# Six weight splits moved into the first feed-forward chunk, routing constants set earlier, and a tail in halves

**Profile.** One profiled execution on the slowest core, in us unless ns is written; L12 is line 12 of the kernel. 1 busy time (PEld: TensorE's weight loads), 2 busy tenths in 40 slices (PEclk: granted clock), 3 DMA queues, 4 the chain that ended last, 5 costly groups with the idle time before them and its releaser, 6 DMA issues.

```text
span 558.7 us, 11765 instructions
## 1 busy us (share of the span) xinstructions
PE 518.4 (93%) x3801; PEld 393.0 (70%) x3801; DVE 405.0 (72%) x1093; ACT 340.2 (61%) x605; POOL 340.9 (61%) x433
## 2 busy tenths in 40 slices
PE   7888889998999999998888988989899999999996
PEld 6666566777888888886555655555678888888884
DVE  4678688586787787676777887988377686776663
ACT  3777666665556555654657677666755655555553
POOL 5888683698777877675412142141488775766663
PEclk9999899999999999999689999999999999999999
DMA  7487760652543233337423434110333453364340
GB/s 184 131 268 226 237 208 3 98 133 77 116 127 121 87 124 110 94 114 244 152 83 126 134 109 143 54 38 2 97 98 110 102 144 122 91 146 119 110 135 19
DMA packets 48549, 67.60 MB, mean 121 GB/s; under 512 B 6625, under 2 KB 18930, under 8 KB 48498
## 3 DMA queue, kind: packets, MB, share of 16 engines
q1 hardware_dynamic: 45392, 66.47, 40.8%
q10 hardware_dynamic: 3106, 0.48, 0.5%
HBM read 53.56 MB, written 13.37 MB: 120 GB/s over the span
## 4 chain that ended last, share of the span: by engine, by line
PE 65%; ACT 11%; DVE 8%; POOL 8%; issue 5%; DMA 3%; SPq 1%; POOLq 0%; ACTq 0%; DVEq 0%
PE bank L993 16%; PE bank L995 15%; PE bank L994 15%; ACT PT L877 5%; PE bank L1170 4%; PE bank L1115 4%; DVE PT L1534 2%; POOL KS L737 2%; PE bank L1147 2%; DVE MEXP L1551 2%; POOL WL L668 1%; DMA head_rows<-PHI 1%; POOL XN L617 1%; PE bank L1094 1%; PE bank L1231 1%
## 5 line engine op out<-in xcount | busy, mean ns | idle before, releaser
L737 POOL TENSOR_TENSOR KS<-PT,QS 128x512 fp32r<-128x512 f32 x144 | 185.7, 1291 | 85.9 <-ACT QS L973 80.2
L968 ACT ACTIVATE bank<-bank 128x512 f32<-128x512 f32 x128 | 74.6, 583 | 103.7 <-PE bank L995 103.2
L1648 DVE TENSOR_TENSOR PT<-CS,bank 128x512 f32<-128x512 f32 x128 | 87.7, 685 | 58.4 <-PE bank L995 56.2
L993 PE MATMUL bank<-XH,WH 128*128 128x512 f32 (+1 forms) x288 | 114.8, 399 | 0.0
L995 PE MATMUL bank<-XH,WL 128*128 128x512 f32 (+1 forms) x288 | 112.3, 390 | 0.0
L994 PE MATMUL bank<-XL,WH 128*128 128x512 f32 (+1 forms) x288 | 112.2, 390 | 0.0
L1551 DVE TENSOR_REDUCE MEXP<-bank 128x4 f32<-128x1024 f32 x64 | 78.3, 1223 | 22.7 <-PE bank L1115 22.0
L1653 DVE TENSOR_TENSOR PT<-PT,bank 128x512 f32<-128x512 f32 x128 | 88.1, 688 | 8.6 <-ACT bank L968 0.8
L973 ACT ACTIVATE QS<-PT 128x512 fp32r<-128x512 f32 x144 | 90.0, 625 | 5.7 <-DVE PT L1653 5.2
L877 ACT ACTIVATE PT<-bank 128x1024 f32<-128x1024 f32 x64 | 65.5, 1025 | 38.6 <-PE bank L1147 38.1
L1170 PE MATMUL bank<-PT,V 128*32 128x256 f32 (+1 forms) x1024 | 64.9, 373 | 0.8 <-ACT OTS L891 0.4
(11 more groups left out here) (198 smaller groups left out, 796.5 us busy)
## 6 DMA issues: line engine op xcount, KB each, us to landing
CS<-combine_rows SPq DMA_DIRECT2D x128, 256.0 KB, 3.2
head_rows<-HP SPq DMA_DIRECT2D x28, 256.0 KB, 3.0
QS<-head_rows SPq DMA_DIRECT2D x28, 256.0 KB, 2.7
KS<-head_rows SPq DMA_DIRECT2D x28, 256.0 KB, 3.2
head_rows<-PHI SPq DMA_DIRECT2D x14, 256.0 KB, 3.6
out_dram<-X SPq DMA_DIRECT2D x4, 256.0 KB, 3.6
stage<-in_L_ffn_gate_w_dram SPq DMA_DIRECT2D x5, 192.0 KB, 3.8
stage<-in_L_ffn_up_w_dram SPq DMA_DIRECT2D x5, 192.0 KB, 3.8
```

The costliest lines, as they stand in the source:

```text
L737: pool.tensor_tensor(GL[:, (u - 1) % 3, :], GG[:, (u - 1) % 3, :], GH[:, (u - 1) % 3, :].bitcast(f32), ALU.subtract).then_inc(F.gl, 1)
L968: act.activation(TH[:, u, :] if u < SHARED else G[u % 3][:, :], G[u % 3][:, :], ACT.Silu).then_inc(F.th, 1)
L993: pe.matmul(out, wh, vh, start=start, stop=False)
L1648: dve.tensor_tensor(ab, CS[:, e % CBUFS, :], U[u % 3][:, :], ALU.mult).then_inc(F.b, 1)
```

**Old kernel.**

| what | value |
|---|---|
| time, median of 3 runs (lowest to highest) | 559.94 us (556.33 to 562.1) |
| the profiled execution: time, span | 560.6 us, 558.7 us |
| TensorE matmul busy | 518.4 us (93%) |
| VectorE busy | 405.0 us (72%) |
| GpSimd busy | 340.9 us (61%) |
| ScalarE busy | 340.2 us (61%) |
| granted TensorE clock, mean | 0.98 |
| the chain that ended last | PE 65%, ACT 11%, DVE 8%, POOL 8%, issue 5%, DMA 3% |

**Computes.**

```
x = x + linear_attention(layernorm(x))   # 16 heads of 8, causal: phi(q) . cumulative phi(k) v / sum, phi = elu + 1
x = x + ffn(layernorm(x))
x = x + softmax_attention(layernorm(x))  # 16 heads of 8, 256 keys per sequence
x = x + ffn(layernorm(x))                # the same weights as the first ffn

def ffn(x):
    # router: sigmoid(x @ router_w.T), the best 2 of 4 groups, the best 4 experts, weights normalised, times 2.5
    # 16 experts of (gate, up, down), 128 x 128 each, all computed, and combined by the routing weights
    routed = sum_e combine[:, e] * ((silu(x @ gate_w[e]) * (x @ up_w[e])) @ down_w[e])
    # a shared expert with 256 hidden features, computed as two units of 128
    return routed + (silu(x @ sh_gate_w) * (x @ sh_up_w)) @ sh_down_w
```

**Change tried.** Three of the 18 weights were split in units 8, 10 and 12 of the first feed-forward chunk, and the others in slots of the first attention. Now six are split in units of that chunk: those of units 2, 4 and 6 get their low half from VectorE, with a semaphore of its own, and those of units 8, 10 and 12 from GpSimd. Slots 16, 17 and 17 lose a split. The order of the pieces changes, and the last piece is loaded after the rows of the last chunk. The routing constants (memsets of GpSimd) are set in slot 8 instead of slot 18. After the last unit of the kernel, VectorE computes the last low half instead of GpSimd; the down matmuls of the last two units take their two products with GH first and only the third waits for GL; the copy of Y, the transposes, the addition and the store are done in two halves of 256 columns.

```diff
--- before.py
+++ after.py
@@ -84,6 +84,7 @@
         self.yt = sem(prefix + "yt")
         self.e1 = sem(prefix + "e1")
         self.res = sem(prefix + "res")
+        self.last_low = sem(prefix + "last_low")
 
 
 def hybrid_block(nc, ins, out):
@@ -254,6 +255,7 @@
         s_raw = [sem(f"pieces_loaded{p}") for p in range(2)]
         s_wh = sem("piece_high_done")
         s_wl = sem("piece_low_done")
+        s_wd = sem("piece_low_done_by_vector")
         s_id = sem("ident_done")
         s_pc = sem("pool_constants_done")
         s_wt = sem("weights_transposed")
@@ -305,10 +307,11 @@
         ITEMS = SLOTS * CHUNKS
         PAIRS = ITEMS // 2
 
-        LOADED = [0, 1, 2, 3, 5, 4]
+        LOADED = [0, 1, 2, 5, 3, 4]
         WEIGHT_ORDER = [UPP * p + i for p in LOADED for i in range(UPP)]
-        PIECE_SLOTS = [9, 9, 10, 10, 11, 11, 14, 15, 16, 16, 17, 17, 24, 24, 25]
-        PIECE_UNITS = {8: 15, 10: 16, 12: 17}
+        PIECE_SLOTS = [9, 9, 10, 10, 11, 11, 14, 15, 16, 24, 24, 25]
+        PIECE_UNITS = {2: 12, 4: 13, 6: 14, 8: 15, 10: 16, 12: 17}
+        POOL_PIECES = len(PIECE_SLOTS) + UPP
 
         POOL_ROUTE_SLOTS = [{23: (0,), 26: (2,), 28: (3,), 30: (5,), 32: (7,)},
                             {27: (0,), 28: (2,), 29: (3,), 31: (5,), 32: (7,)}]
@@ -469,19 +472,24 @@
             piece(0)
             piece(1)
             constant_rows()
-            for c in range(1, CHUNKS):
-                first_rows(c)
-                if c < CHUNKS - 1:
-                    piece(2 * c)
-                    piece(2 * c + 1)
+            first_rows(1)
+            piece(2)
+            piece(3)
+            first_rows(2)
+            piece(4)
+            first_rows(3)
+            piece(5)
             for c in range(CHUNKS):
                 rows(0, c)
             for c in range(CHUNKS):
                 spread_rows(c)
             for c in range(CHUNKS):
                 rows(1, c)
-            store(CHUNKS - 1)
-            sp.wait_ge(s_out, 16 * CHUNKS)
+            for h in range(2):
+                t = (CHUNKS - 1) * CT + h * CT // 2
+                sp.wait_ge(FF[1].res, CHUNKS + h)
+                sp.dma_start(out_tiles[:, t:t + CT // 2, :], X[:, t:t + CT // 2, :]).then_inc(s_out, 16)
+            sp.wait_ge(s_out, 16 * (CHUNKS + 1))
 
 
         @block.gpsimd
@@ -696,7 +704,7 @@
                         late_ones()
                     if n == 7:
                         qk_low()
-                    if n == 18:
+                    if n == 8:
                         route_constants()
                     if n == 2:
                         constant_rows()
@@ -730,13 +738,13 @@
             def unit(k, c, u, cur, prev, more):
                 F = FF[k]
                 n = c * UNITS + u
-                if cur if u >= 1 else prev:
+                if cur if u >= 1 else prev and (k == 0 or cur):
                     pool.wait_ge(F.gh, n)
                     if u >= 4 or prev:
                         pool.wait_ge(F.d, n - 3)
                     pool.tensor_tensor(GL[:, (u - 1) % 3, :], GG[:, (u - 1) % 3, :],
                                        GH[:, (u - 1) % 3, :].bitcast(f32), ALU.subtract).then_inc(F.gl, 1)
-                if k == 0 and cur and not prev and u in PIECE_UNITS:
+                if k == 0 and cur and not prev and PIECE_UNITS.get(u, 0) >= POOL_PIECES:
                     low_weight(PIECE_UNITS[u])
                 if prev and u == 12 and k == 0:
                     norm_pool(LN[2], c - 1)
@@ -835,7 +843,7 @@
             def high_weight(q):
 
                 m = q // UPP
-                act.wait_ge(s_raw[m % 2], 48 * (m // 2 + 1 + (LOADED[m] == PIECES - 1)))
+                act.wait_ge(s_raw[m % 2], 48 * (m // 2 + 1 + (PIECES - 1 in LOADED[m % 2:m + 1:2])))
                 act.activation(three_of(WH[:, WEIGHT_ORDER[q], :, :]), three_of(stage[:, m % 2, q % UPP, :, :]),
                                ACT.Copy).then_inc(s_wh, 1)
 
@@ -975,7 +983,12 @@
                     high_weight(PIECE_UNITS[u])
                 if prev and u == 2:
                     act.wait_ge(F.d, UNITS * c)
-                    act.activation(OTT[:, :], Y[:, :], ACT.Copy).then_inc(F.yt, 1)
+                    if k == 1 and not cur:
+                        for h in range(2):
+                            half = slice(h * CHUNK // 2, (h + 1) * CHUNK // 2)
+                            act.activation(OTT[:, half], Y[:, half], ACT.Copy).then_inc(F.yt, 1)
+                    else:
+                        act.activation(OTT[:, :], Y[:, :], ACT.Copy).then_inc(F.yt, 1)
                 if prev and u == 16 and k == 0:
                     halves(LN[2], c - 1)
                 if k == 0 and cur and prev and not more and u in (7, 9):
@@ -1297,6 +1310,14 @@
                     i = pe.transpose(bank[0:EXPERTS, P * t:P * (t + 1)], C[:, t, :], ident[:, :])
                 i.then_inc(A.e5, 1)
 
+            def late_weight(w):
+
+                q = WEIGHT_ORDER.index(w)
+                if q < POOL_PIECES:
+                    pe.wait_ge(s_wd, q - len(PIECE_SLOTS) + 1)
+                else:
+                    pe.wait_ge(s_wl, q - UPP + 1)
+
             def unit(k, c, u, cur, prev, more):
                 F, A, L = FF[k], AT[k], LN[2 * k + 1]
                 n = c * UNITS + u
@@ -1321,7 +1342,7 @@
                     vh, vl = ch(XH, c, CHUNK), ch(XL, c, CHUNK)
                     w = weights_of(u)
                     if k == 0 and not prev and w in WEIGHT_ORDER[len(PIECE_SLOTS):]:
-                        pe.wait_ge(s_wl, WEIGHT_ORDER.index(w) + 1)
+                        late_weight(w)
                     if u >= 3 or prev:
                         pe.wait_ge(F.gg, n - 2)
                     three(G[u % 3][:, :], WH[:, w, 0, :], WL[:, w, 0, :], vh, vl).then_inc(F.g, 1)
@@ -1331,19 +1352,35 @@
                 if cur if u >= 3 else prev:
                     du = (u - 3) % UNITS
                     w = weights_of(du)
-                    pe.wait_ge(F.gl, n - 2)
-                    if du == 0 and prev:
-                        pe.wait_ge(F.yt, c)
-                    if du == 0 and not prev and k == 1:
-                        pe.wait_ge(A.q2, ITEMS)
-                    if du == 0 and not prev and k == 0:
-                        pe.wait_ge(A.th, CHUNKS - 1)
-                    three(Y[:, :], WH[:, w, 2, :], WL[:, w, 2, :], GH[:, du % 3, :], GL[:, du % 3, :],
-                          start=(du == 0), stop=(du == UNITS - 1)).then_inc(F.d, 1)
+                    if k == 1 and not cur and u:
+                        pe.wait_ge(F.gh, n - 2)
+                        pe.matmul(Y[:, :], WH[:, w, 2, :], GH[:, du % 3, :], start=False, stop=False)
+                        pe.matmul(Y[:, :], WL[:, w, 2, :], GH[:, du % 3, :], start=False, stop=False)
+                        if du == UNITS - 1:
+                            pe.wait_ge(F.last_low, 1)
+                        else:
+                            pe.wait_ge(F.gl, n - 2)
+                        pe.matmul(Y[:, :], WH[:, w, 2, :], GL[:, du % 3, :], start=False,
+                                  stop=(du == UNITS - 1)).then_inc(F.d, 1)
+                    else:
+                        pe.wait_ge(F.gl, n - 2)
+                        if du == 0 and prev:
+                            pe.wait_ge(F.yt, c)
+                        if du == 0 and not prev and k == 1:
+                            pe.wait_ge(A.q2, ITEMS)
+                        if du == 0 and not prev and k == 0:
+                            pe.wait_ge(A.th, CHUNKS - 1)
+                        three(Y[:, :], WH[:, w, 2, :], WL[:, w, 2, :], GH[:, du % 3, :], GL[:, du % 3, :],
+                              start=(du == 0), stop=(du == UNITS - 1)).then_inc(F.d, 1)
                 if prev and u == 4:
                     pe.wait_ge(F.yt, c)
                     for t in range(CT):
-                        i = pe.transpose(TP[:, P * t:P * (t + 1)], OTT[:, P * t:P * (t + 1)], ident[:, :])
+                        half = 2 * t // CT if k == 1 and not cur else 0
+                        if half and t == CT // 2:
+                            i.then_inc(F.e1, 1)
+                            pe.wait_ge(F.yt, c + 1)
+                        i = pe.transpose((BANK[0] if half else TP)[:, P * t:P * (t + 1)], OTT[:, P * t:P * (t + 1)],
+                                         ident[:, :])
                     i.then_inc(F.e1, 1)
                 if prev and u == 15 and k == 0:
                     pe.wait_ge(LN[2].xn, 2 * c)
@@ -1651,7 +1688,25 @@
                         if u >= 3 or prev:
                             dve.wait_ge(F.gl, n - 2)
                         dve.tensor_tensor(gg, ab, G[u % 3][:, :], ALU.mult).then_inc(F.gg, 1)
-                if prev and u == 5:
+                if k == 0 and cur and not prev and u in PIECE_UNITS and PIECE_UNITS[u] < POOL_PIECES:
+                    q = PIECE_UNITS[u]
+                    w = WEIGHT_ORDER[q]
+                    dve.wait_ge(s_wh, q + 1)
```

(15 more changed lines are left out.)

**Predicted.** TensorE was taken to set the pace around each of the three places changed. The terms -1.5 - 0.8 + 0.5 - 1.8 = -3.6 us led from 559.9 to 556.3 us, range 552.8 to 559.3.

**Effect.** Run time stayed within half a per cent, down by 0.41%.

| what | before | after |
|---|---|---|
| median of 20 runs | 559.76 us | 557.26 us |
| lowest to highest | 556.33 to 563.36 us | 553.78 to 565.38 us |
| profiled execution: time, span | 560.6 us, 558.7 us | 559.11 us, 557.4 us |
| mean granted TensorE clock of the profiled execution | 0.98 | 0.975 |
| ratio after to before | | 0.9959 (0.9939 to 0.9979) |

The kernel is faster by 0.4%: 2.3 us of 559.8 us, with an interval of 1.2 to 3.4 us. The forecast was 3.6 us.

What follows compares the result with a forecast made beforehand.

Steps and rivals of the forecast that it cites:

- The wait for XN: First attention, at 61.76: TensorE no longer stands still 1.52 us until GpSimd has scaled XN; 1.5 us counted as gained.
- The low clock behind the wait: First attention, value matmuls after XN: of 1.6 us or so lost at low clock, 0.8 us counted as gained.
- The first feed-forward chunk: VectorE's three added subtractions, the first waiting for ScalarE's high half, start a product over 1 us late; 0.5 us lost.
- The tail: After the last unit: VectorE's low half 1.1 us, overlapping halves about 0.5 us, earlier store 0.2 us; 1.8 us gained.
- The constants to slot 8: GpSimd's routing constants leave the path ahead of XN's scaling, 0.9 of 3.8 us removed; at slot 8 they cost nothing.
- The strongest way to slower: VectorE's waits delay products of units 3, 5 and 7, GpSimd's backlog grows some 4 us, attention's gain lost: 562 us.

**Why the direction was right and the sum too large.**

The main cause of the measured 2.3 us (ratio 0.9959, 0.9939 to 0.9979) is two separate savings on TensorE's path. The tail alone, put on the kernel before, gave 1.7 us, read from the trace and again at equal clock (-1.7 +- 0.4 us; equal clock means that differences in the mean granted clock are taken out with the fitted 0.37 us for each 0.001 of it). The moved splits alone, with the constants moved and the tail as before, gave 1.4 +- 0.4 us at equal clock: TensorE no longer waits for GpSimd's scaling of XN at about 60 us, less 0.6 us lost in the feed-forward chunk. Together they are 3.1 us, and the whole change measured -2.9 +- 0.35 us at equal clock.

That 2.9 us and the 2.3 us differ by the clock, as far as can be told: the 20 runs of the kernel before behind the 2.3 us were on average 1.2 us faster than the 58 later ones, which by the same slope would be a mean clock 0.003 higher (an estimate, as their clock is not on record).

The forecast had four terms: -1.5 us for the wait in the first attention, -0.8 us for the low clock behind it, +0.5 us in the first feed-forward chunk and -1.8 us in the tail, together -3.6 us. Without the clock they are -2.8 us, against -2.9 +- 0.35 us measured at equal clock. That this fits so well is in part luck, as the first and the third term below show.

- **The wait for XN (-1.5 us): right in mechanism, and near the most that it gives.** GpSimd had four low halves and the constants ahead of the scaling. With three halves gone (six splits now sit in the feed-forward chunk, but three of them stood there before), the statistics set its start, as forecast, and XN is ready at 59.3 us. In three executions with XN late, TensorE's transposes of it started at 61.76, 61.61 and 61.60 us (the second with five dummy products in the wait). With the splits moved they started at 60.12 us in the changed kernel and at 60.16, 60.95 and 61.06 us in three variants of it. In the two that started last, the matmuls that wait for a transfer of head rows started at 57.88 and 58.00 us instead of 57.06 and 57.11 us, and the last of them was 0.5 us late from before 50 us. With XN late, idle time of 1.3 to 1.5 us behind that wait could have taken up such a delay; now it shows. So this term is 0.5 to 1.6 us. Whether the new order of the loads makes that transfer late more often is not shown.
- **The low clock behind the wait (-0.8 us): the step that the runs don't bear out.** The profile before lost 1.6 us at 1.2 GHz behind the idle 1.52 us, and the forecast took half of it as something that would come back. With the tail alone changed, a program that is the same up to there, TensorE waited 1.29 us in the same place and kept 2.4 GHz, and its value matmuls took 0.86 us instead of 1.51 us. So such a wait isn't followed by low clock every time, and one profile had been taken for the rule. The changed kernel's mean clock is 0.9806 over 20 runs, against 0.9793 over 58 of the kernel before; the difference is worth 0.5 +- 1.3 us. With the wait filled by dummy products (five or twelve, 24 runs) it was 0.9806 as well, 0.5 +- 1.6 us. No gain of clock is shown, and one of 0.8 us is not excluded. What sets off the low clock at 62 us in that one execution stays open.
- Low clock also moves about elsewhere. The changed kernel's profile loses 2.9 us in the second attention, which the change doesn't touch, to stretches at 1.2 GHz that the profile before had in other places; its granted clock was 0.77 from 330 to 345 us. The kernel before with five dummy products in the first attention had 0.77 there too, and the kernel before itself 1.00.
- The Trainium skill, "TensorE: Matmul & The Clock Gate", section "What's actually happening", says that how many matmuls run at the low clock at the start of a kernel can differ between its runs. The traces here show a difference between executions in the middle of a kernel: the same sixteen matmuls took 1.51 us in one and 0.86 us in the next.
- **The first feed-forward chunk (+0.5 us): the size right (0.6 us), the reason wrong.** The forecast had the product behind VectorE's first split start over 1 us late, waiting for ScalarE's high half. ScalarE had it done at 102.92 us, 1.3 us before VectorE took it up, and the product started 3.15 us earlier than before, in step with everything around it. The loss is on GpSimd: one small product took 0.60 us instead of 0.31 us and the scaling of XN 1.89 us instead of 1.57 us, each while VectorE ran a subtraction with both operands in SBUF. With those subtractions cut from 384 to 16 columns, and the waits left in place, they took 0.28 and 1.58 us and the lead of 3.1 us was kept. All three profiles with the full subtractions show the longer durations and the loss, and all five others neither. GpSimd has no slack there, so both delays reach TensorE's wait for the routing weights. The times of that cut kernel don't show the 0.6 us back (0.2 +- 0.5 us slower than the changed kernel at equal clock); why stays open.
- The Trainium skill, "SBUF — State Buffer", section "Who interferes with whom", has this rule: a VectorE instruction with two SBUF inputs and a GpSimd instruction that reads SBUF share one read port, and the one that comes second is blocked. The trace agrees from both sides: VectorE's three equal subtractions took 0.91 and 0.77 us where a large GpSimd instruction (128x512) was already running, and 0.56 us where only one of 128x4 was ending.
- **The tail (-1.8 us): right at 1.7 us.** ScalarE's wait for the last down matmuls fell from 2.40 to 1.32 us, 1.1 us as forecast, and the halves of copy, transposes, addition and store together gave 0.6 us where 0.7 us was expected.
- **The constants to slot 8: counted as needed, and not.** The forecast took them as part of the 3.8 us to be removed. With them back in slot 18 the scaling started at 57.68 us against 57.74 us, and GpSimd still waited 0.58 us for the statistics. That kernel was 0.6 +- 0.5 us slower than the changed one at equal clock. It was in its profile that the head rows came late (1.44 us of waiting), and whether the edit has to do with it stays open.
- The strongest way to slower, that VectorE's waits would delay three units and make GpSimd's backlog grow by 4 us, didn't come: all three high halves were done before VectorE took them up, and the lead over the kernel before shrank by 0.6 us in all.

**What to carry to other kernels.**

Before a stretch at low clock is put into a sum as something a change will give back, see it in more than one execution, or compare kernels at equal mean clock: here 0.001 of it is 0.37 us, and the clock of the kernel before, from 0.938 to 0.992, scatters by more than the whole change. Taking away a wait gives at most the distance to the next thing on the path: here 1.5 us (61.60 - 60.12) when a transfer came in time, and 0.65 us (61.60 - 60.95) when it came about 0.8 us later. When work is moved from GpSimd to VectorE, look at what GpSimd does beside it: VectorE's subtractions of two operands in SBUF lengthened two of GpSimd's instructions by 0.3 us each, which matters where GpSimd is the one without slack.

**What the hardware showed beyond the forecast.**

- Time and mean granted clock lie on one line for all eight kernels, 0.37 us for each 0.001, with a scatter of 0.7 us; nearly all of the spread from 556 to 576 us of the kernel before is the clock (0.992 at one end, 0.938 at the other).
- The delay between VectorE and GpSimd goes both ways: VectorE +0.35 and +0.21 us (0.91 and 0.77 us against 0.56 us), GpSimd +0.29 and +0.32 us. VectorE was the longer one where GpSimd had started first.
- Twelve fp32 products of 128x128 appear as 24 matmuls and took 2.94 us, 0.12 us each; five took 1.38 us.
